# Group sums in eight 512-column matmuls, and the squares of 58 pairs added up on VectorE

### Which function is being tuned?

```python
def ternary_quant(w_fp32, g=64):
    w = w_fp32.astype(bfloat16)
    w_g = w.reshape(-1, g)
    scale = clip(mean(abs(w_g), axis=-1, keepdims=True), 1e-08, None)
    q = clip(round(w_g / scale), -1, 1)
    return (q * scale).reshape(w.shape)          # value of the expression

gu = einsum('bsd,hd->bsh', x, ternary_quant(w_gate_up))
gate, up = split(gu, 2, axis=-1)
h = silu(gate) * up                              # 8192 features
hn = h * rsqrt(mean(h * h, axis=-1) + eps)
return einsum('bsh,dh->bsd', hn, ternary_quant(w_proj))
```

### What does the change do?

The group sums use moving operands of 512 columns: eight matmuls leave two partial sums of each group in a full bank, and VectorE adds the two halves with a reduction before it makes the scale. The squares of both halves of a pair go into one tile `hsq` of 1024; for the first 58 pairs VectorE adds them to a float32 tile `ssq`. After the 58th pair VectorE forms the low part `ssl` (the sum less its upper 16 bits), and four matmuls with the matrix of ones sum high and low parts over the features into bank 7. The last six pairs go to TensorE as before. `ssq` and `ssl` lie where `Hb` has its last pairs, so the products from pair 60 on wait for these four matmuls. `gs` takes the place of the attention mask and the identity.

```diff
+NSQ = 58
...
+    gs = at("gs", 256, F32, o); o += 512
...
-    hsq = [at("hsq%d" % i, 512, BF16, o + KB * i) for i in range(2)]; o += 2 * KB
+    hsq = at("hsq", 1024, BF16, o); o += 2 * KB
...
+    ssq = at("ssq", TQ, F32, HO + 120 * KB)
+    ssl = at("ssl", TQ, BF16, HO + 124 * KB)
...
-        mov = a2[j % 2][:, :].rearrange("p (u c m) -> p u c m", u=2, c=16)
-        for c in range(16):
-            ii = e.matmul(bank(6, 0, 256), on4[:, :], mov[:, :, c, :],
-                          start=(c == 0), stop=(c == 15))
+        mov = a2[j % 2][:, :].rearrange("p (u c m) -> p u c m", u=2, c=8)
+        for c in range(8):
+            ii = e.matmul(bank(6), on4[:, :], mov[:, :, c, :], start=(c == 0), stop=(c == 7))
...
+    def pe_rms_sums(e):
+        e.wait_ge(S["ssq_low"], 1)
+        high = ssq[:, :].bitcast(BF16).rearrange("p (n x) -> p n x", x=2)[:, :, 1]
+        for half in range(2):
+            hs = slice(half * 512, half * 512 + 512)
+            for x, mov in enumerate((high[:, hs], ssl[:, hs])):
+                ii = e.matmul(bank(7), onh[:, half * 128:half * 128 + 128], mov,
+                              start=(half == 0 and x == 0), stop=False)
+        ii.then_inc(S["rms_mm"], 1)
...
                     pe_gsum(e, j + 2)
-                    if j:
+                    if j == NSQ + 1:
+                        pe_rms_sums(e)
+                    if j > NSQ:
                         pe_rms(e, n - 2)
                         pe_rms(e, n - 1)
...
     def act_sq(e, n):
         j, half = n // 2, n % 2
         e.wait_ge(S["h_done"], n + 1)
-        if n >= 2:
-            e.wait_ge(S["rms_mm"], n - 1)
+        if 0 < j <= NSQ:
+            e.wait_ge(S["ssq_add"], j)
+        elif j > NSQ:
+            e.wait_ge(S["rms_mm"], n - 2 * NSQ)
...
     def dve_scale(e, j):
...
-        e.tensor_scalar(sc[j % 2][:, :], bank(6, 0, 256), 1.0 / 128,
-                        1e-8, AL.mult, AL.max).then_inc(S["sc_done"], 1)
+        g = bank(6).rearrange("p (u x m) -> p u m x", u=2, x=2)
+        own(e, e.tensor_reduce(gs[:, :].rearrange("p (u m) -> p u m", u=2), g, AX.X, AL.add))
+        e.tensor_scalar(sc[j % 2][:, :], gs[:, :], 1.0 / 128, 1e-8, AL.mult, AL.max).then_inc(
+            S["sc_done"], 1)
...
+    def dve_ssq(e, j):
+        e.wait_ge(S["sq_done"], 2 * j + 2)
+        if j == 0:
+            ii = e.tensor_scalar(ssq[:, :], hsq[:, :], 1.0, None, AL.mult)
+        else:
+            ii = e.tensor_tensor(ssq[:, :], ssq[:, :], hsq[:, :], AL.add)
+        ii.then_inc(S["ssq_add"], 1)
+        if j == NSQ - 1:
+            e.wait_ge(S["ssq_add"], NSQ)
+            high = ssq[:, :].bitcast(BF16).rearrange("p (n x) -> p n x", x=2)[:, :, 1]
+            e.tensor_tensor(ssl[:, :], ssq[:, :], high, AL.subtract).then_inc(S["ssq_low"], 1)
...
     def dve_h(e, n):
...
+        if n == 2 * 60:
+            e.wait_ge(S["rms_mm"], 1)
...
                 dve_quant(e, j + 1)
+            if 0 < j <= NSQ:
+                dve_ssq(e, j - 1)
             if j < NGU:
                 dve_h(e, 2 * j)
```

More of the change, by code:

```diff
@@ L146, in build_nc @@
     bias = at("bias", 64, F32, o); o += 256
-    mask = at("mask", 256, BF16, o); o += 512
-    ident = at("ident_s", 128, BF16, o); o += 256
     on4 = at("on4s", 128, BF16, o); o += 256
@@ L153, in build_nc @@
     eps = at("eps", 8, F32, o); o += 32
+    mask = at("mask", 256, BF16, o)
+    gs = at("gs", 256, F32, o); o += 512
+    ident = at("ident_s", 128, BF16, o); o += 256
     C2 = o
+    o += 256
     silu = [at("silu%d" % i, 512, BF16, o + KB * i) for i in range(2)]; o += 2 * KB
-    hsq = [at("hsq%d" % i, 512, BF16, o + KB * i) for i in range(2)]; o += 2 * KB
+    hsq = at("hsq", 1024, BF16, o); o += 2 * KB
     sc = [at("sc%d" % i, 256, BF16, o + 512 * i) for i in range(2)]; o += KB
@@ L200, in build_nc @@
              "sc_done", "abs_done", "qt_done", "gu_mm", "silu_done", "h_done",
-             "sq_done", "rms_mm", "rms_std", "inv_done", "inv_cp", "dn_mm", "dn_ev",
+             "sq_done", "ssq_add", "ssq_low", "rms_mm", "rms_std", "inv_done", "inv_cp", "dn_mm", "dn_ev",
              "wk_ld0", "wk_ld1", "wv2_ld", "wv3_ld"]
@@ L295, in pe_gsum @@
             e.wait_ge(S["sc_done"], j)
-        mov = a2[j % 2][:, :].rearrange("p (u c m) -> p u c m", u=2, c=16)
-        for c in range(16):
-            ii = e.matmul(bank(6, 0, 256), on4[:, :], mov[:, :, c, :],
-                          start=(c == 0), stop=(c == 15))
+        mov = a2[j % 2][:, :].rearrange("p (u c m) -> p u c m", u=2, c=8)
+        for c in range(8):
+            ii = e.matmul(bank(6), on4[:, :], mov[:, :, c, :], start=(c == 0), stop=(c == 7))
         ii.then_inc(S["g_mm"], 1)
     def pe_rms(e, n):
+        half = n % 2
         e.wait_ge(S["sq_done"], n + 1)
-        e.matmul(bank(7), onh[:, (n % 2) * 128:(n % 2) * 128 + 128], hsq[n % 2][:, :],
-                 start=(n == 0), stop=(n == 2 * NGU - 1)).then_inc(S["rms_mm"], 1)
+        e.matmul(bank(7), onh[:, half * 128:half * 128 + 128], hsq[:, half * 512:half * 512 + 512],
+                 start=False, stop=(n == 2 * NGU - 1)).then_inc(S["rms_mm"], 1)
+    def pe_rms_sums(e):
[7 more added lines that the diff above has]
+        ii.then_inc(S["rms_mm"], 1)
     def pe_oproj(e, dd, half, h0, h1):
@@ L460, in act_sq @@
         e.wait_ge(S["h_done"], n + 1)
-        if n >= 2:
-            e.wait_ge(S["rms_mm"], n - 1)
-        e.activation(hsq[n % 2][:, :], Hb[:, j * TQ + half * 512:j * TQ + half * 512 + 512],
+        if 0 < j <= NSQ:
+            e.wait_ge(S["ssq_add"], j)
+        elif j > NSQ:
+            e.wait_ge(S["rms_mm"], n - 2 * NSQ)
+        e.activation(hsq[:, half * 512:half * 512 + 512], Hb[:, j * TQ + half * 512:j * TQ + half * 512 + 512],
                      AF.Square).then_inc(S["sq_done"], 1)
@@ L507, in act_prog @@
         act_sq(e, 2 * NGU - 1)
-        e.wait_ge(S["rms_mm"], 2 * NGU)
+        e.wait_ge(S["rms_mm"], 2 * (NGU - NSQ) + 1)
         e.wait_ge(S["dve"], dve_at["eps"])
```

### What does the profiler show before the change?

How to read it: one execution, slowest core, us unless ns; L and a number is a source line. 1 busy time by engine, 2 the same in 40 slices (tenths; PEclk the granted TensorE clock), 3 DMA queues, 4 the chain that set the end, 5 groups by cost and what they waited for, 6 DMA issues and landing times.

```text
span 2480.5 us, 31057 instructions; the slowest of 8 cores (2468.8 to 2480.5 us)
## 1 busy us (share of the span) xinstructions
PE 2353.9 (95%) x11712; PEld 1145.3 (46%) x11712; DVE 1206.0 (49%) x1539; ACT 836.8 (34%) x1047; POOL 100.0 (4%) x187
## 2 busy tenths in 40 slices
PE   0999999989997899999999999999999999999998
PEld 0444444434443344554455555544555445555554
DVE  1630055645565222555555555555555565555554
ACT  0111255545554313333333333333333322222220
POOL 1000000000000200000000000000000000000000
PEclk9999999999998899999999999999999999999999
DMA  9946244675587952333333333333333355555551
GB/s 193 245 91 111 36 80 84 99 112 92 92 119 111 150 135 60 69 68 63 64 64 66 68 68 68 68 64 63 63 66 69 69 123 119 119 119 119 119 119 54
DMA packets 223730, 233.20 MB, mean 94 GB/s; under 512 B 189536, under 2 KB 189792, under 8 KB 209376
## 3 DMA queue, kind: packets, MB, share of 16 engines
q0 software_dynamic: 26352, 134.23, 32.8%
q1 hardware_dynamic: 197232, 96.98, 17.5%
HBM read 302.22 MB, written 16.78 MB: 129 GB/s over the span
## 4 chain that ended last, share of the span: by engine, by line
PE 90%; DMA 5%; DVE 2%; issue 2%; ACT 1%; SPq 0%; DVEq 0%; ACTq 0%; POOLq 0%
PE PS L359 36%; PE PS L380 18%; PE PS L230 8%; PE PS L245 7%; PE PS L298 7%; PE PS L309 5%; PE PS L237 4%; PE PS L285 2%; PE PS L264 2%; DMA PTB<-P 1%; DMA XT_own<-XN 1%; PE PS L304 1%; DMA PTA<-P 1%; DMA Xf<-x_p 1%; DVE sm L553 1%
## 5 line engine op out<-in xcount | busy, mean ns | idle before, releaser
L359 PE MATMUL PS<-XT_own,w 128*128 128x512 bf16 x4096 | 894.7, 379 | 0.0
L359 PEld LDWEIGHTS PS<-XT_own,w 128*128 128x128 bf16 x4096 | 400.8, 98 | 483.1
L448 ACT ACTIVATE a<-w 128x4096 bf16<-128x4096 bf16 x96 | 346.6, 3611 | 331.0 <-DMA w<-wf_p 320.1
L380 PE MATMUL PS<-Hb,w 128*128 128x512 bf16 x2048 | 448.1, 379 | 1.8 <-DVE Hb L607 1.8
L607 DVE TENSOR_TENSOR Hb<-silu,PS 128x512 bf16<-128x512 bf16 x128 | 87.5, 684 | 528.1 <-ACT silu L456 528.1
L553 DVE TENSOR_REDUCE sm<-PS 128x1 f32<-128x1024 f32 (+1 forms) x192 | 183.3, 955 | 330.2 <-PE PS L269 194.0
L380 PEld LDWEIGHTS PS<-Hb,w 128*128 128x128 bf16 x2048 | 200.6, 98 | 238.0 <-issue 3.3
L456 ACT ACTIVATE silu<-PS 128x512 bf16<-128x512 f32 x128 | 76.5, 597 | 551.9 <-PE PS L359 551.9
L595 DVE SCALAR_TENSOR_TENSOR w<-w,sc 128x1024 uint32<-128x1024 uint32 x192 | 225.9, 1218 | 0.0
L597 DVE TENSOR_TENSOR w<-w,a 128x4096 bf16<-128x4096 bf16 x96 | 220.1, 2293 | 10.7 <-DVE w L595 0.9
L423 ACT ACTIVATE P<-PS,sm 128x1024 bf16<-128x1024 f32 (+1 forms) x192 | 171.8, 895 | 146.5 <-DVE sm L553 117.1
(11 more groups left out here) (67 smaller groups left out, 1346.8 us busy)
## 6 DMA issues: line engine op xcount, KB each, us to landing
w<-wf_p POOLq DMA_DIRECT2D x94, 1024.0 KB, 9.4
Xf<-x_p SPq DMA_DIRECT2D x16, 1024.0 KB, 6.8
Wq<-wq_p POOLq DMA_DIRECT2D x16, 512.0 KB, 10.4
Wk<-wk_p POOLq DMA_DIRECT2D x16, 512.0 KB, 6.8
Wo<-wo_p POOLq DMA_DIRECT2D x32, 256.0 KB, 11.9
accd<-ev SPq DMA_DIRECT2D x16, 512.0 KB, 4.9
act<-accd SPq DMA_DIRECT2D x16, 512.0 KB, 6.3
xr<-x_t SPq DMA_DIRECT2D x16, 512.0 KB, 7.3
```

Of the source, the lines that this page charges most:

```text
L359: ii = e.matmul(bank(bk + u), w_stat(j, u, c), XT[0][:, k:k + 512], start=(c == 0), stop=(c == 15))
L380: ii = e.matmul(bank(bk + half), w_stat(j, u, c), Hb[:, k * TQ + half * 512:k * TQ + half * 512 + 512], start=(k == 0), stop=(k == 63))
L448: e.activation(a2[j % 2][:, :], w[j % 4][:, :], AF.Abs, scale=2.0).then_inc(S["abs_done"], 1)
```

### What were the times without the change?

| | before |
|---|---|
| median of 3 runs | 2492.76 us (2490.23 to 2912.35) |
| profiled execution, its own time | 2482.23 us |
| profiled execution, span of the slowest core | 2480.5 us (cores 2468.8 to 2480.5) |
| granted TensorE clock, mean of each core | 0.987 to 0.990 |
| busy, whole span: TensorE | 2353.9 us (95%) |
| busy: VectorE | 1206.0 us (49%) |
| busy: ScalarE | 836.8 us (34%) |
| chain that ended last: TensorE | 90% |
| of it group sums (L298) / squares (L304) | 7% / 1% |

### What was predicted before the run?

TensorE, a gapless chain in the gate/up stage, was taken as the bound; 2492.8 less 24 us for the squares and 2 us for the group sums gave 2466 us, 1.0% less, range 2454 to 2479 us.

### Did it help?

Run time went down by 1.1%.

| | before | after |
|---|---|---|
| ratio to before | 1 | 0.9894 (95% interval 0.9866 to 0.9921) |
| median | 2492.76 us (3 runs) | 2465.26 us (2461.5 to 2467.96, 4 runs) |
| profiled execution, its own time | 2482.23 us | 2463.14 us |
| span of the slowest core | 2480.5 us | 2461.2 us |
| granted TensorE clock, by core | 0.987 to 0.990 | 0.986 to 0.989 |

In some executions the cores of one die are granted a lower clock, and a median over few runs can fall between the two kinds (a fourth run took the median of before, the base of the forecast, from 2492.76 to 2686.45 us), so the ratios compare the other runs alone.

What follows compares the result with a forecast made beforehand.

Steps and rivals of the forecast that it cites:

- the end of the sum: Whole kernel: 2492.8 - 24 - 2 = 2466 us, 1.0% less, with no term for anything behind the gate/up stage.
- What bounds the stage: Gate/up stage: TensorE bounds it, each pair a gapless chain of 64 projection matmuls, 16 group-sum matmuls and two for squares.
- The squares, 24.1 us: Gate/up stage, TensorE: 116 of 128 square matmuls go, four come in; 112 saved at 0.43 us for two, 24.1 us.
- The group sums, 2 us over 96 sums: TensorE: 16 matmuls of 256 columns become 8 of 512, same columns; 1.75 us becomes 1.70 us; 2 us taken, not a halving.
- the row of 13.60 us: Gate/up profile row of projection matmuls, 63 records, one apparently missing; divided by 64 for 0.21 us per 512-column matmul.
- VectorE's work, about 2 us per pair, free: Gate/up stage: add under 1.4 us and reduction below 0.7 us fit VectorE's 7.50 us of idle time per pair.
- The way to the other side: Gate/up stage: add waits for ScalarE's squares; TensorE waiting 0.9 us in 58 pairs costs 52 us, about 2519 us.

### Why the prediction came out, and the step that failed

The forecast was 2466 us, 1.0% less than before; measured were 2465.26 us and a ratio of 0.9894 (0.9866 to 0.9921). The mechanism in the gate/up stage was right. The step that failed is the end of the sum: it took 24 and 2 us off the whole time, as if nothing behind the stage changed and the wide group sums gained in all 96 tiles. The stage gained 25.5 us, but from its first matmul to the end of the core only 23.0 us were gained, on average over the eight cores of the profiled executions. Point by point:

**What bounds the stage.** The prediction took a pair of the gate/up stage for a gapless chain of TensorE work. Right: a pair took 64 projection matmuls, a group sum of 1.75 us and squares of 0.43 us; after the change the chain holds the matmuls and a sum of 1.73 us, still without a gap. With 112 matmuls of 512 columns put back that wait for nobody, the stage took 1021.6 us instead of 997.3 us, against 1022.8 us before. **The main cause of the gain is that 112 matmuls of 512 columns left an engine that was never idle.**

**The squares, 24.1 us.** With the squares moved and the group sums left as they were, the stage took 998.6 us, 24.2 us less than before, and the kernel 0.9886 (0.9841 to 0.9931) of its time. The net count mattered: 116 matmuls left, four came in once at the end for 0.88 us.

**The group sums, 2 us over 96 sums.** The prediction refused to count half the instructions as half the time, since the columns stay the same. Right: with the wide sums alone the kernel took 1.0001 (0.9950 to 1.0052) of its time, and the stage 1.3 us less, 0.02 us for each of its 64 sums. Two sums lie ahead of the stage; the other 30, in the down projection, brought nothing (next but one point), so the term was 1.3 us. Its working was faulty too: the row of 13.60 us holds 63 projection matmuls because the window begins in the middle of a series, and the prediction divided by 64. That gives 1.70 us for eight, and 0.05 us over 96 sums would be about 5 us; it took 2 us all the same. Divided by 63 it is 0.216 us and 1.73 us for eight, as measured. The 1.75 us of sixteen matmuls of 256 columns are 109.4 ns each, the 1.73 us of eight of 512 are 216 ns. The Trainium skill ("TensorE: Matmul & The Clock Gate", section "Wait — 56ns, not 53.3ns?") gives the distance of back-to-back matmuls at the full clock as the columns over 2.4 GHz plus about 2.5 ns; by that eight matmuls fewer save an estimated 20 ns per sum, and the traces agree (0.02 us).

**VectorE's work, about 2 us per pair, free.** In the gate/up stage this was right. The work came to 1.77 us, the add 1.22 us of it (the bound was 1.4 us) and the reduction 0.68 us (the bound was 0.7 us). Of 7.50 us of idle time 5.25 us were left. That the room is real was shown by adding nearly 4 us more per pair in the same place: the stage stayed at 997.4 us and the ratio at 0.9910 (0.9873 to 0.9948).

**Behind the stage, nothing was forecast to change.** Two things did. First, near the start of the down projection TensorE waits for VectorE to make a scale: 3.3 us before and 4.0 us after, on every core, since there the reduction (0.70 us) stands in the chain. The wait was 4.0 us with the wide sums alone and 3.3 us with the squares alone, so this cost is shown. It uses up what the 30 wide sums of the down projection gain, about 0.6 us: on cores whose granted clock stayed at 1.00, that stage took 498.1 us before (two cores) and 498.1 to 498.2 us with wide sums (three cores of the run with the additional VectorE work).

Second, TensorE was idle for 2.2 to 2.4 us instead of 1.8 us ahead of the down projection, because VectorE began its last product about 0.4 us late. On seven of the eight cores the first 32 matmuls then ran in part at a lower granted clock (on the slowest core 0.81 over these matmuls, 8.75 us instead of 7.07 us). The same late start stands in the run with the 112 matmuls put back, and none in the run with the additional VectorE work, whose instructions there are the same; what causes it is open.

Together the mean down projection grew from 499.4 to 501.4 us and the idle time ahead of it by 0.4 us, and that is the difference between 25.5 and 23.0 us.

**The way to the other side.** The add could have held up the products by waiting for ScalarE's squares, which stand behind the absolute value of the next weights. It did not: the square was done at 1514.5 us, the add came at 1518.10 us, behind the quantization. The product that the add moves is needed by TensorE only when its banks are used again, three token halves on; that is a whole pair, 15.54 us, after the matmuls that it reads have ended.

That the median came out within 1 us of the forecast is partly luck: the interval of the ratio leaves room for a gain of 20 to 33 us, and can't tell 26 us from 23 us.

### What carries over to other kernels?

On an engine without gaps count columns, not instructions: the same columns in half as many matmuls gained 0.02 us per sum, and taking matmuls of 512 columns away gained 0.216 us each. Work can be moved to an engine that is half idle at 1.77 us per pair for 0.43 us gained on the bound, as long as its results are needed late enough; how late is read from the waits of the bounding engine, not from the busy shares, and in every stage: the reduction that cost nothing in the gate/up stage cost TensorE 0.7 us at the start of the down projection. A sum of gains in one stage needs a term for what happens behind it. Where two changes come together, the stage's own length from the trace tells them apart to 0.1 us when the ratio of whole runs, with an interval of half a per cent, can't.

### What did the runs show of the hardware?

The down projection varied by more than the group sums brought. From its first to its last matmul start it took 498.1 to 499.8 us on the cores of before, 501.0 to 502.8 us after, but 498.1 to 500.6 us in the run with four times the work in the add, whose down projection has the same instructions. The windows of the first 100 us, each on its slowest core, show the granted clock (us, PE, PEld, DVE, ACT, POOL busy, PEclk, DMA share, GB/s). Before:

```profile
1972.00:2072.00 100.00, 96.44 (x486) 48.13 (x487) 64.62 (x48) 26.85 (x11) 2.76 (x6) 0.98 0.55 119
```

After:

```profile
1950.00:2050.00 100.00, 95.93 (x423) 42.44 (x424) 64.12 (x52) 24.93 (x11) 2.64 (x5) 0.95 0.49 118
```

The first 32 matmuls took 7.07 us before and 8.75 us after in the chains of waits, at a granted clock of 1.00 and 0.81. Ahead of them TensorE had been idle for 1.8 us and 2.2 us, waiting for the last product. The second wait, for the scale, was 3.3 us before and 4.0 us after; some cores lost clock behind it and some kept 1.00. Why some cores lose more than others was not tried.
